# A copy of turned probabilities ahead of the norm's scalings, a norm's sums ahead of a low half, and five more rounded halves on ScalarE, in an attention and expert-layer kernel

## The chip, the cores and the metric
One core of one Trainium2 chip. The time is device time in microseconds (us) of one execution; for the kernel before it is the median of three runs. Engines are called PE (TensorE matmuls), PEld (TensorE's weight loads), DVE (VectorE), ACT (ScalarE), POOL (GpSimd) and SP (SyncE, here only a DMA queue).

## What is computed
128 sequences of 64 tokens with 128 features, x and a context of the same shape. A normalised x attends to the context (16 heads of 8 features, relu on all projections), the result is added to x; then a layer of 8 experts, of which each token takes the 4 with the largest routing weights.

```python
# x, ctx: (128, 64, 128)
qp = relu(layernorm(x) @ Wq.T); kp = relu(ctx @ Wk.T); vp = relu(ctx @ Wv.T)
A = softmax(8 ** -0.5 * einsum('bqhd,bkhd->bhqk', qh, kh))       # 16 heads of 8
x = x + einsum('bhqk,bkhd->bqhd', A, vh).reshape(B, N, 128)
y = layernorm(x)
w = softmax(y @ router_w); keep the 4 largest of 8, divide by their sum
h = gelu(einsum('bsd,edh->bseh', y, up_w))                       # up_w (8, 128, 512)
x = x + sum over e of w[e] * (h[e] @ down_w[e])                  # down_w (8, 512, 128)
```

## The kernel before
**Tiling.** The 8192 tokens go in G = 16 groups of 512 tokens (four pairs of sequences). Features lie on the partitions. Every fp32 product is made of three fp32r matmuls (`three`, L933 to L935): each operand is split into a rounded high half and a low half, and hi x hi, lo x hi and hi x lo are added up in PSUM.

**Staging.** A group passes three stages: `front` (context and first norm turned, K, V and Q projected and moved by DMA into block form), `back` (scores, softmax, AV, first residual, second norm, routing) and `experts` (32 units, 8 experts of 4 chunks of 128 hidden features). `by_group` writes the order of every engine by hand. Its step g has 32 slots; in each slot come experts of group g, front of group g+2 and back of group g+1, in that order. Ahead of step 0 lies a head in which front of groups 0 and 1 and back of group 0 run without experts. Steps 14 and 15 have no front, step 15 no back. Each engine's instructions keep their order; engines meet only through semaphores.

**An expert unit (slot s).** PE makes the up projection `up(s)` into p_u, which has two banks; ACT applies gelu from p_u into h_full (L616). The rounded half h_hi is made either by ACT with a second gelu from p_u (L621, slots in ACT_HI) or by DVE with a cast of h_full (L894, DVE_HI). The low half h_lo = h_full - h_hi is made by POOL (L525, POOL_LOW) or by DVE (L897, DVE_LOW). In slot s PE also runs the down projection `down(s - 3)`, which needs both halves of that unit. Since p_u has two banks, `up(s + 2)` waits for h_hi(s) where ACT makes it, and for h_full(s) else. Every fourth slot has a copy wb of the expert's weight (ACT, L600), a product with it (`weigh`, DVE, L872) and a sum (POOL, L515). ACT_HI holds the even slots but 12; POOL_LOW the odd slots below 25 but 19, and 0, 2, 4, 6, 10.

**Around the change.** NORM1 = 9: DVE takes the sums of the first norm (`moments`), POOL the root (`inv_root`, L461). XN1 = 12: DVE scales x into xn (`normalise`, four instructions, L687), which PE turns in slot 15 (L939). EXP = 12: ACT applies exp to the four pairs' probabilities. Slots 13 to 16: PE turns one pair each into the one buffer p_s (L1043), which DVE (pairs 0 and 1, `turned_out`, L743) or ACT (pairs 2 and 3, L584) copies to probsT; slots 14 to 17: AV matmuls (L1064), then DVE's `divide`. NORM2 = 18: the last statistics of the second norm, its sums (`spreads`), POOL's root; slot 19: scaling into xn; slot 22: PE turns it (L939), ACT and DVE make x_hi and x_lo; slot 24: routing logits (L1088, L1090). Slot 2 of the next step: PE turns the routing weights w_split (L1146).

`keep_busy(n)` is n transposes (L922) that nothing reads, put where PE would idle in the head.

Of the kernel before, what the change touches and what calls it, by code (L numbers as in the profile page):

```python
# [18 lines left out]
def build(nc, x, ctx_in, wq, wk, wv, router_w, up_w, down_w, out):  # L19
# [54 lines left out]
    NH = 4  # L74


    ACT_HI = [slot for slot in range(0, U, 2) if slot != EXP]
    DVE_HI = [slot for slot in range(U) if slot not in ACT_HI]
    POOL_LOW = [slot for slot in range(U) if (slot % 2 and slot < POWERS[0] and slot != 19) or slot in (0, 2, 4, 6, 10)]
    DVE_LOW = [slot for slot in range(U) if slot not in POOL_LOW]  # L80
# [6 lines left out]
    with ExitStack() as stack:  # L87
# [169 lines left out]
        def f32(ap):  # L257
            return ap.bitcast(F32)
# [89 lines left out]
        def begun(g, n=1):  # L348

            return not isinstance(g, int) or g >= n  # L350
# [93 lines left out]
        def _(pool):  # L444
# [16 lines left out]
                nc.gpsimd.tensor_tensor(rstd[:], var_eps[:], minus_half[:], ALU.pow).then_inc(rstd_ready[k], 1)  # L461

            def front(g, odd, slot):
                if slot == NORM1:
                    inv_root(g, 0)
                if slot == XN1 and not begun(g):

                    pool.wait_ge(xn_ready[0], 1)
                    nc.gpsimd.memset(v_rows[:], 0.0).then_inc(v_zeroed, 1)
                    pool.wait_ge(v_zeroed, 1)  # L470
                    for hp in range(2):
                        for r in range(PAIRS):
                            nc.gpsimd.memset(v_rows[SEQ * hp:SEQ * (hp + 1), r, :, hp, DH * T:], 1.0).then_inc(v_zeroed, 1)
                    pool.wait_ge(v_zeroed, 1 + 2 * PAIRS)

                    sel = raw_pick().rearrange("p (e m) -> p e m", e=E)
                    nc.gpsimd.memset(sel, 0.0).then_inc(pool_const, 1)
                    pool.wait_ge(pool_const, 6)
                    nc.gpsimd.affine_select(out=sel, in_=sel, compare_op=ALU.not_equal, fill=1.0, base=0,
                                            pattern=[[-1, E], [0, P]], channel_multiplier=1).then_inc(pool_const, 1)  # L480
                    pool.wait_ge(pool_const, 7)
                    nc.gpsimd.affine_select(out=sel, in_=sel, compare_op=ALU.not_equal, fill=1.0, base=-E,
                                            pattern=[[-1, E], [0, P]], channel_multiplier=1).then_inc(pool_const, 1)
                if g == 0 and slot == Q_OUT + 1 or g == 1 and slot == K_MOVE:

                    pool.wait_ge(q_hi_ready, g + 1)
                    pool.wait_ge(q_lo_ready, g + 1)
                    if g:
                        pool.wait_ge(scores_ready, PAIRS)
                    spread(nc.gpsimd, 1, q_rows_of, q_placed_by_pool)  # L490
# [139 lines left out]
        def _(dve):  # L630
# [60 lines left out]
            def front(g, odd, slot):  # L691
                if slot == NORM1:
                    dve.wait_ge(x_loaded, 16 * (g + 1))
                    moments(g, 0, x_in[:, odd])
                    if not begun(g):
                        split_projections()
                if slot == V_OUT and not begun(g):
                    split_router()
                if slot == XN1:
                    if begun(g, 2):  # L700

                        dve.wait_ge(x2_turned, g - 1)
                    elif begun(g):

                        dve.wait_ge(x_turned, g)
                    normalise(g, 0, x_in[:, odd])
                if slot == TURN_C:
                    dve.wait_ge(cT_hi_ready, g + 1)
                    nc.vector.tensor_tensor(cT_lo[:], p_t[:], f32(cT_hi[:]), ALU.subtract).then_inc(cT_lo_ready, 1)
                if slot == TURN_X:  # L710
                    dve.wait_ge(xT_hi_ready, g + 1)
                    nc.vector.tensor_tensor(xT_lo[:], x_bank(g), f32(xT_hi[:]), ALU.subtract).then_inc(xT_lo_ready, 1)
                if slot == K_OUT:
                    dve.wait_ge(k_hi_ready, g + 1)
                    for b in range(2):
                        i = nc.vector.scalar_tensor_tensor(
                            out=k_lo[:, b, :, :], in0=p_t[:].rearrange("p (r b k) -> p b r k", b=2, k=SEQ)[:, b, :, :],
                            scalar=0.0, in1=f32(k_hi[:, b, :, :]), op0=ALU.max, op1=ALU.subtract)
                    i.then_inc(k_lo_ready, 1)
                if slot == Q_OUT:  # L720

                    if begun(g):
                        dve.wait_ge(q_placed, q_moves(g))
                    if begun(g) and not begun(g, 3):
                        dve.wait_ge(q_placed_by_pool, SPREAD * g)
                    dve.wait_ge(q_made, g + 1)
                    by_half = x_bank(g).rearrange("p (r b k) -> p b r k", b=2, k=SEQ)
                    nc.vector.tensor_scalar(q_hi[:], by_half, 0.0, None, ALU.max).then_inc(q_hi_ready, 1)
                    dve.wait_ge(q_hi_ready, g + 1)
                    for b in range(2):  # L730
                        i = nc.vector.scalar_tensor_tensor(out=q_lo[:, b, :, :], in0=by_half[:, b, :, :], scalar=0.0,
                                                           in1=f32(q_hi[:, b, :, :]), op0=ALU.max, op1=ALU.subtract)
                    i.then_inc(q_lo_ready, 1)
                if slot == V_MOVE and not begun(g):
                    split_up()

            def turned_out(g, r):

                dve.wait_ge(turned, PAIRS * g + r + 1)
                if begun(g):  # L740

                    dve.wait_ge(av_done, PAIRS * g + r - 1)
                nc.vector.tensor_copy(probsT[:, r % 2].rearrange("p t m -> p (t m)"),  # L743
                                      pair_bank(g, r)[:].rearrange("p s m -> p (s m)")).then_inc(pT_ready, 1)

            def divide(g, r):
# [17 lines left out]
                                                inv[rows].unsqueeze(3).broadcast_to([SEQ, T, 2, DH]), ALU.mult)  # L764
                i.then_inc(o_read, 1)

            def back(g, odd, slot, beside):
                if slot == 0 and not begun(g):

# [12 lines left out]
                if slot == EXP:  # L782

                    turned_out(g, 0)
                    turned_out(g, 1)
                    divide(g, 0)
                    if not begun(g):
                        split_down(0)
# [15 lines left out]
                if slot == NORM2:  # L804
                    i.then_inc(ln_step[1], 1)
                    spreads(g, 1)
                if slot == NORM2 + 1:

                    dve.wait_ge(x_turned, g + 1 + beside)
                    normalise(g, 1, x1[:, odd])  # L810
# [71 lines left out]
            def experts(g, odd, slot):  # L882
                first = not begun(g)
                if slot % CH == 3:
                    if slot > CH:
                        weigh(g, slot // CH - 1)
                    elif not first:
                        weigh(g - 1, E - 1)
                dve.wait_ge(h_full_ready, U * g + slot + 1)
                if slot in DVE_HI:  # L890
                    if slot >= NH or not first:

                        dve.wait_ge(down_done, U * g + slot - NH + 1)
                    nc.vector.tensor_copy(h_hi[:, slot % NH, :], h_full[:, slot % NH, :]).then_inc(h_hi_dve, 1)  # L894
                if slot in DVE_LOW:
                    high_done(dve, g, slot)
                    nc.vector.tensor_tensor(h_lo[:, slot % NH, :], h_full[:, slot % NH, :], f32(h_hi[:, slot % NH, :]),  # L897
                                            ALU.subtract).then_inc(h_lo_dve, 1)
                if slot == OUT and not first:
                    residual(g - 1, 1 - odd)  # L900

# [16 lines left out]
        def _(pe):  # L918
# [38 lines left out]
            def front(g, odd, slot):  # L957
# [24 lines left out]
                    project_values(g, 0, PAIRS // 2)  # L982
                if slot == V_OUT:
                    project_values(g, PAIRS // 2 if begun(g, 2) else 0, PAIRS).then_inc(v_made, 1)
                if slot == TURN_X:

                    pe.wait_ge(xn_ready[0], g + 1)
                    if begun(g, 2):
                        pe.wait_ge(v_ready, g + 1)
                    elif begun(g):  # L990

                        pe.wait_ge(k_hi_ready, g + 1)
                        pe.wait_ge(k_lo_ready, g + 1)
                    turn(x_bank(g), xn).then_inc(x_turned, 1)
                    if not begun(g, 2):
                        keep_busy(8)
# [10 lines left out]
            def back(g, odd, slot, beside):  # L1007
                if slot < EXP and slot % SCORE_EVERY == SCORE_AT:
# [17 lines left out]
                                              k_rows[:, j, :, r, :], start=True, stop=True)  # L1026
                    mm.then_inc(scores_ready, 1)
                    if not begun(g) and r in (1, 2):
                        keep_busy(8 if r == 1 else 4, p_y[:, 1, 0:P])
                if EXP + 1 <= slot < EXP + 1 + PAIRS:  # L1030
                    r = slot - EXP - 1
                    if r == 0:
# [152 lines left out]
```

## Time and profile before
| | us |
|---|---|
| runs | 1154.07, 1149.01, 1144.27 |
| median | 1149.01 |
| profiled execution | 1144.68 |
| its span | 1142.9 |

The mean granted clock of PE was 0.987 of full over the span. The page of the profile tells the busy time of each engine, then groups of instructions by line (count, busy time, mean length, and the idle time of the engine just ahead of them with what released it), and the chain of work that ended last. Of the span about 100 us are the head and its way into step 0, then come steps of the same length, then about 50 us of experts alone. Busy times of PE are times in which a matmul was in the pipeline: two that follow each other overlap in the records, so the distance of their starts tells what the array spends on one.

### The profile page before, as it was taken

The page shows a single profiled execution, that of the slowest core. Times are in us where ns is not written, and L with a number is a line of the kernel's source. Part 1 is how long each engine was busy: PE and PEld are TensorE (multiplying, and loading weights), DVE is VectorE, ACT ScalarE, POOL GpSimd, SP SyncE. Part 2 cuts the span into 40 slices and gives each one's busy share as a digit, 9 for nine tenths or more (in the row PEclk, how much of TensorE's full clock was granted, in tenths as well). Part 3 has the DMA queues.
Part 4 walks back from the last instruction along what each step waited for, and adds up shares of the span by engine and source line. Part 5 has one row for each costly group of instructions (what it writes and reads, how often), then busy time and mean ns, then how long its engine had stood idle before and what let it go on. Part 6 is the DMA issues. An engine that isn't in the chain of part 4 may idle for free.

```text
span 1142.9 us, 18909 instructions
## 1 busy us (share of the span) xinstructions
PE 1109.3 (97%) x6107; PEld 926.3 (81%) x6107; DVE 958.0 (84%) x1939; ACT 687.9 (60%) x1111; POOL 691.3 (60%) x561
## 2 busy tenths in 40 slices
PE   4889999999999999999999999999999999999998
PEld 4778788887888888788887888888788888878876
DVE  6678888988889888888988888798888988887877
ACT  2336565666656656665666656566665656666564
POOL 6244665747657484755748566584765748476673
PEclk7899999999999999999999999999999999999999
DMA  8732714436362443625235361443636243350000
GB/s 170 135 72 38 60 30 49 39 54 58 47 52 29 52 45 47 65 38 49 34 54 51 46 64 26 51 38 56 56 47 50 32 56 40 48 46 11 1 10 10
DMA packets 131200, 55.97 MB, mean 49 GB/s; under 512 B 84384, under 2 KB 129824, under 8 KB 131104
## 3 DMA queue, kind: packets, MB, share of 16 engines
q1 hardware_dynamic: 129760, 53.18, 38.7%
q0 software_dynamic: 768, 1.07, 0.9%
q8 instruction: 51, 0.84, 0.3%
q10 hardware_dynamic: 576, 0.52, 0.3%
q14 instruction: 45, 0.37, 0.2%
HBM read 12.78 MB, written 4.19 MB: 15 GB/s over the span
## 4 chain that ended last, share of the span: by engine, by line
PE 89%; DVE 5%; SPq 2%; issue 2%; POOL 1%; DMA 1%; ACT 1%; DVEq 0%; POOLq 0%
PE p_u L933 11%; PE p_y L933 10%; PE p_u L935 10%; PE p_u L934 10%; PE p_y L935 10%; PE p_y L934 10%; PE p_m L1064 9%; PE p_s L1043 5%; PE p_s L1025 4%; PE p_y L1115 2%; PE p_t L939 2%; SPq L336 2%; PE p_t L935 1%; PE p_t L934 1%; PE p_t L933 1%
## 5 line engine op out<-in xcount | busy, mean ns | idle before, releaser
L525 POOL TENSOR_TENSOR h_lo<-h_full,h_hi 128x512 fp32r<-128x512 f32 x256 | 342.1, 1344 | 256.5 <-DVE h_hi L894 246.9
L616 ACT ACTIVATE h_full<-p_u 128x512 f32<-128x512 f32 x512 | 306.8, 599 | 309.1 <-PE p_u L935 298.0
L897 DVE TENSOR_TENSOR h_lo<-h_full,h_hi 128x512 fp32r<-128x512 f32 x256 | 225.0, 884 | 48.0 <-ACT h_hi L621 44.5
L933 PE MATMUL p_u<-x_hi,up_hi 128*128 128x512 f32 x512 | 215.6, 421 | 1.3 <-ACT h_hi L621 1.3
L933 PE MATMUL p_y<-h_hi,dn_hi 128*128 128x512 f32 x512 | 205.4, 401 | 1.7 <-POOL h_lo L525 0.6
L935 PE MATMUL p_u<-x_hi,up_lo 128*128 128x512 f32 x512 | 202.0, 395 | 0.0
L935 PE MATMUL p_y<-h_hi,dn_lo 128*128 128x512 f32 x512 | 201.8, 394 | 0.0
L934 PE MATMUL p_u<-x_lo,up_hi 128*128 128x512 f32 x512 | 201.4, 393 | 0.0
L934 PE MATMUL p_y<-h_lo,dn_hi 128*128 128x512 f32 x512 | 201.1, 393 | 0.0
L894 DVE CAST h_hi<-h_full 128x512 fp32r<-128x512 f32 x272 | 159.8, 588 | 22.3 <-ACT h_full L616 18.8
L621 ACT ACTIVATE h_hi<-p_u 128x512 fp32r<-128x512 f32 x240 | 143.1, 596 | 0.0
L515 POOL TENSOR_TENSOR acc<-acc,prod 128x512 f32<-128x512 f32 x94 | 133.5, 1421 | 2.5 <-DVE prod L872 2.5
L505 POOL TENSOR_TENSOR expert_p<-e_base,logits 128x8 f32<-128x8 f32 x60 | 110.9, 1866 | 28.7 <-DVE logits L823 28.7
L933 PEld LDWEIGHTS p_y<-h_hi,dn_hi 128*128 128x128 f32 x512 | 96.1, 188 | 36.3 <-issue 14.5
L1064 PEld LDWEIGHTS p_m<-v_rows,probsT 128*128 128x128 f32 x992 | 116.8, 192 | 1.5 <-DVE probsT L743 0.3
L1064 PE MATMUL p_m<-v_rows,probsT 128*128 128x36 f32 x992 | 117.0, 286 | 0.0
L935 PEld LDWEIGHTS p_y<-h_hi,dn_lo 128*128 128x128 f32 x512 | 96.1, 188 | 23.4
L935 PEld LDWEIGHTS p_u<-x_hi,up_lo 128*128 128x128 f32 x512 | 96.1, 188 | 22.8
L934 PEld LDWEIGHTS p_y<-h_lo,dn_hi 128*128 128x128 f32 x512 | 96.2, 188 | 21.1
L933 PEld LDWEIGHTS p_u<-x_hi,up_hi 128*128 128x128 f32 x512 | 97.0, 189 | 15.9 <-ACT h_hi L621 1.5
L934 PEld LDWEIGHTS p_u<-x_lo,up_hi 128*128 128x128 f32 x512 | 97.0, 190 | 14.1
L600 ACT COPY wb<-p_y 128x512 f32<-128x512 f32 x128 | 75.0, 586 | 34.1 <-PE p_y L1115 34.1
(153 smaller groups left out, 1618.3 us busy)
## 6 DMA issues: line engine op xcount, KB each, us to landing
k_rows<-k_hi SPq DMA_DIRECT2D x124, 64.0 KB
k_rows<-k_lo SPq DMA_DIRECT2D x124, 64.0 KB
q_rows<-q_hi SPq DMA_DIRECT2D x120, 64.0 KB
q_rows<-q_lo SPq DMA_DIRECT2D x120, 64.0 KB
x_in<-in_x_dram SPq DMA_DIRECT2D x16, 256.0 KB, 9.4
c_in<-in_ctx_dram SPq DMA_DIRECT2D x16, 256.0 KB, 9.2
v_rows<-v_sb SPq DMA_DIRECT2D x64, 64.0 KB, 5.5
out_dram<-c_in SPq DMA_DIRECT2D x16, 256.0 KB, 6.9
```

Of the source, the lines that this page charges most:

```text
L505: nc.gpsimd.tensor_tensor(expert_p[:, r, :], e_base[:], logits[:, r, :], ALU.pow).then_inc(powers, 1)
L515: nc.gpsimd.tensor_tensor(acc[:], acc[:] if e >= 2 else prod[:, 0, :], prod[:, e % 2, :], ALU.add).then_inc(acc_ready, 1)
L525: nc.gpsimd.tensor_tensor(h_lo[:, slot % NH, :], h_full[:, slot % NH, :], f32(h_hi[:, slot % NH, :]), ALU.subtract).then_inc(h_lo_pool, 1)
L600: nc.scalar.copy(wb[:], p_y[:, (e + 1) % 2, :]).then_inc(wb_ready, 1)
L616: nc.scalar.activation(h_full[:, slot % NH, :], p_u[:, slot % 2, :], ACT.Gelu_apprx_tanh).then_inc(h_full_ready, 1)
L621: nc.scalar.activation(h_hi[:, slot % NH, :], p_u[:, slot % 2, :], ACT.Gelu_apprx_tanh).then_inc(h_hi_act, 1)
L894: nc.vector.tensor_copy(h_hi[:, slot % NH, :], h_full[:, slot % NH, :]).then_inc(h_hi_dve, 1)
L897: nc.vector.tensor_tensor(h_lo[:, slot % NH, :], h_full[:, slot % NH, :], f32(h_hi[:, slot % NH, :]), ALU.subtract).then_inc(h_lo_dve, 1)
L933: nc.tensor.matmul(out, lhs_hi, rhs_hi, start=start, stop=False)
L934: nc.tensor.matmul(out, lhs_hi, rhs_lo, start=False, stop=False)
L935: return nc.tensor.matmul(out, lhs_lo, rhs_hi, start=False, stop=stop)
L1064: mm = nc.tensor.matmul(o_bank(g, r)[:, t * w:(t + 1) * w], probsT[:, r % 2, t, :], vr[:, :, :, t], start=True, stop=True)
```

## The change
Four parts:
1. In steps 0 to 13, `normalise` of the first norm is no longer called in `front` in slot 12, ahead of the two copies of turned pairs, but in `back`, between the copy of pair 0 and that of pair 1. POOL's root of the first norm moves from slot 9 to slot 10 for groups from 2 on.
2. In slot 18, DVE's h_lo (L897) comes behind the sums of the second norm and no longer ahead of the last statistics. The wait for h_full, which every slot had, now stands only where DVE reads it.
3. ACT_HI gains slots 9, 11, 19, 21 and 23: in these ACT makes h_hi with a second gelu, and DVE's cast goes.
4. In the head, `keep_busy` runs 11 and 9 transposes instead of 8 and 4 behind the scores of pairs 1 and 2 of group 0, and 8 new ones follow group 1's value projections.

```diff
-    ACT_HI = [slot for slot in range(0, U, 2) if slot != EXP]
+    ACT_HI = [slot for slot in range(U) if slot % 2 == 0 and slot != EXP or slot in (NORM1, NORM1 + 2, NORM2 + 1, NORM2 + 3, NORM2 + 5)]
...
-                if slot == NORM1:
+                if slot == (NORM1 + 1 if begun(g, 2) else NORM1):
                     inv_root(g, 0)
...
-                if slot == XN1:
-                    if begun(g, 2):
-
-                        dve.wait_ge(x2_turned, g - 1)
-                    elif begun(g):
+                if slot == XN1 and not begun(g, 2):
+                    if begun(g):
 
                         dve.wait_ge(x_turned, g)
                     normalise(g, 0, x_in[:, odd])
...
+            def low_half(g, slot):
+                dve.wait_ge(h_full_ready, U * g + slot + 1)
+                high_done(dve, g, slot)
+                nc.vector.tensor_tensor(h_lo[:, slot % NH, :], h_full[:, slot % NH, :], f32(h_hi[:, slot % NH, :]),
+                                        ALU.subtract).then_inc(h_lo_dve, 1)
+
...
                     turned_out(g, 0)
+                    if begun(g) and beside:
+
+                        dve.wait_ge(x2_turned, g)
+                        normalise(g + 1, 0, x_in[:, 1 - odd])
                     turned_out(g, 1)
                     divide(g, 0)
...
                     spreads(g, 1)
+                    if begun(g):
+                        low_half(g - 1, slot)
...
-                dve.wait_ge(h_full_ready, U * g + slot + 1)
                 if slot in DVE_HI:
+                    dve.wait_ge(h_full_ready, U * g + slot + 1)
...
-                if slot in DVE_LOW:
-                    high_done(dve, g, slot)
-                    nc.vector.tensor_tensor(h_lo[:, slot % NH, :], h_full[:, slot % NH, :], f32(h_hi[:, slot % NH, :]),
-                                            ALU.subtract).then_inc(h_lo_dve, 1)
+                if slot in DVE_LOW and (slot != NORM2 or g == G - 1):
+                    low_half(g, slot)
...
                     project_values(g, PAIRS // 2 if begun(g, 2) else 0, PAIRS).then_inc(v_made, 1)
+                    if g == 1:
+                        keep_busy(8, p_y[:, 1, 0:P])
...
-                        keep_busy(8 if r == 1 else 4, p_y[:, 1, 0:P])
+                        keep_busy(11 if r == 1 else 9, p_y[:, 1, 0:P])
```

## Rows read from the trace of the kernel before

**Rows 1.** Busy shares of the page: busy us, share of the span, instructions
```profile
PE 1109.3 (97%) x6107; PEld 926.3 (81%) x6107; DVE 958.0 (84%) x1939; ACT 687.9 (60%) x1111; POOL 691.3 (60%) x561
```
**Rows 2.** Busy time by stretch: length, engines, clock, DMA share, GB/s
```profile
core 0: us, PE busy (x) PEld busy (x) DVE busy (x) ACT busy (x) POOL busy (x), PEclk, DMA share, GB/s
...
40.00:50.00 10.00, 7.36 (x46) 6.70 (x46) 9.16 (x8) 3.84 (x4) 3.44 (x6) 0.76 0.81 191
...
506.00:574.00 68.00, 67.89 (x379) 56.78 (x378) 58.80 (x122) 42.70 (x71) 42.56 (x34) 1.00 0.43 49
```
**Rows 3.** The chain that ended last, in order of time: start, us, what
```profile
509.72 1.72 PE p_m L1064 x16
...
577.45 1.72 PE p_m L1064 x16
```
**Rows 4.** Who waited for whom, whole span: us in total, times, longest
```profile
PEld p_y L933 <- issue: 15.3, 34, 1.0
...
PEld p_t L939 <- DVE xn L687: 9.2, 16, 2.6
PEld p_m L1146 <- DVE w_split L860: 7.9, 16, 1.4
...
PEld p_s L1043 <- DVE probsT L743: 2.9, 15, 0.4
```
**Rows 5.** Timeline of PE, slots 21 and 22: start, us, instruction
```profile
595.90 0.40 PE L933 MATMUL p_u<-x_hi,up_hi 128*128 128x512 f32 x1
...
597.99 0.39 PE L935 MATMUL p_u<-x_hi,up_lo 128*128 128x512 f32 x1
598.39 0.47 PE L933 MATMUL p_y<-h_hi,dn_hi 128*128 128x512 f32 x1
598.70 0.39 PE L934 MATMUL p_y<-h_lo,dn_hi 128*128 128x512 f32 x1
...
599.33 0.66 PE L939 MATMUL p_t<-ident,xn 128*128 128x128 f32 x4
```
**Rows 6.** Timeline of PE, slots 13 and 14
```profile
573.24 1.06 PE L1043 MATMUL p_s<-ident,probs 128*128 128x128 f32 x8
...
576.04 0.27 PE L935 MATMUL p_t<-w_hi,cT_lo 128*128 128x128 f32 x1
576.36 1.09 PE L1043 MATMUL p_s<-ident,probs 128*128 128x128 f32 x8
```
**Rows 7.** Timeline of DVE, slot 12
```profile
573.67 1.49 DVE L687 TENSOR_SCALAR xn<-x_in,mean_var,rstd 128x128 f32<-128x128 f32 x4
575.09 1.21 DVE L743 COPY probsT<-p_s 128x1024 f32<-128x1024 f32 x1
```
**Rows 8.** Timeline of DVE, slots 18 to 25
```profile
593.82 0.69 DVE L897 TENSOR_TENSOR h_lo<-h_full,h_hi 128x512 fp32r<-128x512 f32 x1 [0.47 <-ACT h_hi L621]
...
596.43 1.82 DVE L897 TENSOR_TENSOR h_lo<-h_full,h_hi 128x512 fp32r<-128x512 f32 x1
...
605.30 0.43 DVE L894 CAST h_hi<-h_full 128x512 fp32r<-128x512 f32 x1 [1.05 <-ACT h_full L616]
```
**Rows 9.** Timeline of POOL, slots 17 to 20
```profile
593.10 0.46 POOL L497 TENSOR_TENSOR x<-x_in,att 128x128 f32<-128x128 f32 x1 [2.02 <-DVE att L763]
595.41 1.02 POOL L461 TENSOR_TENSOR rstd<-var_eps,minus_half 128x4 f32<-128x4 f32 x1 [1.85 <-DVE var_eps L682]
596.40 1.29 POOL L515 TENSOR_TENSOR acc<-acc,prod 128x512 f32<-128x512 f32 x1
```
**Rows 10.** Groups of instructions on the page: DVE's casts, busy, mean ns
```profile
L894 DVE CAST h_hi<-h_full 128x512 fp32r<-128x512 f32 x272 | 159.8, 588 | 22.3 <-ACT h_full L616 18.8
```
**Rows 11.** Timeline of ACT, slot 19
```profile
594.03 0.60 ACT L616 ACTIVATE h_full<-p_u 128x512 f32<-128x512 f32 x1 [0.31 <-PE p_u L935]
```
**Rows 12.** Timeline of PE, head
```profile
42.18 1.11 PE L1025 MATMUL p_s<-k_rows,q_rows 128*128 128x128 f32 x8 [0.99 <-DVE probs L780]
...
44.57 1.39 PE L1025 MATMUL p_u<-k_rows,q_rows 128*128 128x128 f32 x8 [0.82 <-DVE probs L780]
...
49.35 1.97 PE L1043 MATMUL p_s<-ident,probs 128*128 128x128 f32 x8 [0.83 <-DVE probs L780]
```

## The prediction
> **What bounds the kernel now.** I read the page's busy shares first [rows 1]: TensorE (PE) is busy 97% of the span, VectorE (DVE) 84%, ScalarE (ACT) and GpSimd (POOL) 60% each. Only what makes PE wait can be worth anything, and there is room for about 3% at most. The table by stretch comes next [rows 2]: about one step in the middle has PE busy for 67.89 of 68 us at the full clock (1.00, the 2.4 GHz level); 40 to 50 us has it busy for 7.36 of 10, at 0.76, so about half of that stretch at the 1.2 GHz level. The chain that ended last gives the period: the same sixteen AV matmuls start at 509.72 and at 577.45 us, 67.7 us apart [rows 3]. A busy PE hides short stops, because a record covers the pipeline behind it; so the third view is the list of waits, with the weight loads (PEld) taken apart [rows 4]. It has three repeated stops: 34 loads ahead of a down projection, idle for 0.45 us each, 16 ahead of the turn of xn (0.58), and 15 ahead of the transposes of the probabilities (0.19), released by DVE's copy of probsT.
>
> The timeline prices them on PE itself, by starts. Undisturbed 512-column matmuls start 0.23 us apart. From 597.99 to 598.39 it is 0.40, and to the next 0.31, since the weights had not been loaded ahead: 0.25 us lost. From 598.70 to 599.33 lies 0.63 where two matmuls need 0.46: 0.17 [rows 5]. The transposes of pair 1 start 0.32 after the matmul at 576.04, of a kind that needs 0.11 (eight transposes last 1.06 in all): 0.21 [rows 6]. In the code these are slot 22's down(19), which waits for h_lo of slot 19; slot 22's turn of xn; and slot 14's transposes, which need pair 0 copied out of p_s. Slot 24's down(21) is a fourth, of the first kind (two such a step make 30 of the 34 loads); I price it like the first, 0.25. So a step loses 0.67 us in slots 22 and 24, in 15 steps (every one that has an attention stage beside it), and 0.21 in slot 14, in the 14 steps that also have a front.
>
> **The change, part by part.**
>
> *Copy of pair 0 ahead of the norm's scalings.* DVE now does four scalings (573.67, 1.49 us), then the copy (575.09, 1.21, to 576.30) [rows 7]; the transposes start 0.06 later. Pair 0's transposes start at 573.24 and last 1.06, so p_s is full at 574.30 [rows 6]. Copied first, it is free at about 575.55, and PE wants it at 576.15: 0.6 us of cover. The scalings then run from 575.5 to 577.0, while DVE would otherwise wait for pair 1, which PE has transposed at 577.2 (576.36 and 1.09, less 0.21) [rows 6]. PE turns their result in slot 15, behind the AV matmuls of slot 14, which last to 579.2 [rows 3]. Gain 0.21 x 14 = 2.9 us. POOL's root one slot later costs nothing: it is needed at 575.5, and three slots lie between.
>
> *Second norm's sums ahead of h_lo(18).* DVE waits 0.47 us for ACT's h_hi(18) and subtracts until 594.51, and only then takes the last sums [rows 8]; POOL's root starts at 595.41 behind them, 0.9 us later, and takes 1.02 [rows 9]. x1 is there at 593.56 [rows 9], so the sums can start at 593.6; with the same 0.9 the root starts at 594.5 and rstd is there at 595.6 instead of 596.4. h_lo(18) ends near 595.2; its reader down(18) is PE's next work behind up(21), which starts at 595.90 and takes 0.7 [rows 5]: 1.4 us of cover.
>
> *Five more rounded halves on ACT (slots 9, 11, 19, 21, 23).* Each takes a cast from DVE (588 ns mean, 272 of them) [rows 10] and adds a gelu of 0.60 to ACT [rows 11]: 80 of each, so DVE loses 47 us (84% to 81%), ACT gains 48 (60% to 65%). The second gelu of a pair starts some 0.5 behind the first. h_full(19) starts at 594.03, so h_hi(19) is there at 595.1. DVE has then no casts in slots 19 and 21: it weighs until 595.8, has h_lo(19) at 596.5 where it now ends at 598.25 [rows 8], and the scalings, at the 1.49 of the row in [rows 7], at 598.0. PE's turn, moved up by what down(19) and it have lost, comes at 599.33 - 0.25 - 0.17 = 598.91. h_hi(21) is there at 597.9 (up(21) from 595.90 takes 0.9 with its tail, the two gelus 1.1), so POOL's h_lo(21), at the 1.3 of its like, is there at 599.3, two slots ahead of down(21). All three stops go: 0.67 x 15 = 10.1 us.
> The price is that p_u is freed later, since up(s+2) waits for h_hi(s) in these slots. The shortest cover of the new ones is slot 19's: 595.1 against up(21) at 595.90 [rows 5, 11], 0.8 us. I cost this at nothing; the bounds are 0 and the 0.25 that an existing stop costs, in each of five slots.
>
> *DVE and POOL in each other's way.* The h_lo at 596.43 took 1.82 us where the one at 593.82 took 0.69; POOL's add ran from 596.40 to 597.69, and DVE ended 0.56 after it [rows 8, 9]. After the change that add and the scalings can meet so. If POOL wins, the scalings end about 0.9 after 597.7, at 598.6, still 0.3 ahead of the turn. The Trainium skill (SBUF — State Buffer, section "SBUF: two separate sides") says that the pair of ports which DVE and POOL share is an exclusive lock, held for a whole instruction by whoever starts first. By that rule, the trace agrees, order alone decides; one lost race leaves the sum as it is, and a second would undo part of it (a rival below).
>
> *Fillers on PE in the head.* 3 and 5 more transposes stand behind the second and third pair's scores, in waits of 0.99 and 0.82 us [rows 12]; at 0.11 each they add 0.34 and 0.57 and stay hidden. Eight more stand behind the second group's value projections, ahead of transposes that start at 49.35 after 0.83 us of waiting for DVE. Here the clock decides: it is low around that row, whose eight transposes last 1.97 us, against 1.06 at the full clock [rows 6, 12]. If less idling keeps it up, the projections end earlier, the fillers take 0.9 and stay hidden, and DVE, which waits for the transposes, starts its copies 0.9 us earlier; I take 1.0, with a little of pair 1's. If it drops all the same, eight fillers begin at 48.5 and take about 1.8: they end 0.7 to 1.0 behind 49.35, and I put the loss at 0.8. I take the gain, as the two waits ahead of the drop shrink from 1.8 to 0.9 us. Ends: -1.0 and +0.8. With the head shifted, a stretch of low clock elsewhere may come or go; I price that like this one, 1.0 either way.
>
> **Sum.** 2.9 + 10.1 + 1.0 = 14.0 us. The profiled execution took 1144.68 us (span 1142.9); it would become 1130.7 (span 1128.9). It lies low among the runs shown (1144.27, 1149.01, 1154.07); the mean of the four is 1148.0, so the time that I predict is 1148.0 - 14.0 = 1134.0.
>
> **Rivals.**
> *The head's clock drops anyway.* The steady part gives 13.0 and the head takes 0.8: 1135.8. For it: it drops now with PE idle for less than half of the time before.
> *Part of the stops stays.* DVE loses the ports twice and the scalings still come last; half the gain: 1148.0 - 7.0 = 1141.0. For it: DVE's long rows in these slots [rows 7, 8]. Against it: each new arrival has 0.3 us or more of cover.
> *The wait only moves.* The transposes of the routing weights in slot 2 already wait for DVE's w_split, 16 times [rows 4]. If that chain did not come forward with PE, it would take the 10.1 back: 1148.0 - 3.9 = 1144.1. Against it: DVE waits 1.05 us for ACT at 605.30, ahead of that chain [rows 8], so it hangs on PE through ACT and comes forward too.
> *Slower: ACT is the last to free p_u.* From slot 18 to 24 all rounded halves are now on ACT. If it falls behind so far that each of the five new slots holds PE for 0.3 us, that is 5 x 16 x 0.3 = 24 against 13: 1148.0 + 11 = 1159. It decides from 0.16 us a slot. Against it: 0.8 us of cover [rows 5, 11], so ACT would have to be 1 us later than these rows.
>
> **How the numbers follow.** About 1%, 11.5 us, is what a measurement of this kernel can tell from no change. Chances: my forecast 0.42, the head's clock 0.25, part of the stops 0.20, the wait moved 0.08, slower 0.05. Faster by over 1% means below 1137.5. Runs lie up to 5 us from their middle, so some 0.8 of the first case fall below it, 0.65 of the second, 0.3 of the third: 0.34 + 0.16 + 0.06, or 0.57 with rounding up. Slower by over 1% has 0.05, the rest 0.38. Range: the low end is 1134.0 less 1.0 for the clock elsewhere and less a run's spread, with some margin: 1126. The high end takes in half the stops and the moved wait, with little spread: 1145.
>
> **What would show it.** A period of 66.8 us between the AV matmuls of two steps (67.7 now); the 34, 16 and 15 waits of the weight loads nearly gone; the copy of pair 0 right behind its transposes; 320 h_hi on ACT and 192 on DVE; var_eps of the second norm ahead of h_lo(18). In the head: clock 1.00 between 40 and 60 us, and, if not, transposes of pair 0 right behind the fillers. I am wrong if the period stays above 67.3, if up projections (p_u) begin to wait for ACT's h_hi, or if the wait for w_split grows.

## The result, and the profile after
The changed kernel took 1142.86 us (median of 15 runs, 1138.91 to 1148.08), the kernel before 1149.01 (15 runs, 1144.24 to 1157.02): a ratio of 0.9931 over all runs, 95% interval 0.9908 to 0.9955, or 7.9 us less (the medians alone differ by 6.2). The profiled execution took 1141.44 us, with a span of 1139.7: only 3.2 less than before.

The page's shares, and the stretches that answer to [rows 1, 2]:
```profile
PE 1099.2 (96%) x6123; PEld 928.3 (81%) x6123; DVE 953.4 (84%) x1859; ACT 723.1 (63%) x1191; POOL 691.5 (61%) x561
```
```profile
40.00:50.00 10.00, 8.68 (x75) 7.97 (x73) 8.65 (x8) 3.18 (x3) 2.15 (x4) 1.00 0.55 129
506.00:574.00 68.00, 67.46 (x378) 57.03 (x378) 59.01 (x116) 45.19 (x76) 42.29 (x33) 1.00 0.41 48
```
DVE has 80 instructions fewer and ACT 80 more, yet DVE's busy time fell by 4.6 us, not by 47: most of what the casts gave up came back as longer instructions (by DVE's groups, the second norm's scalings grew from 17.7 to 47.0 us in all, and `var_eps` from 5.6 to 20.6). In the head the clock is 1.00 where it was 0.76. From the chain that ended last, rows two steps apart that answer to [rows 3] (start, us, what):
```profile
243.39 1.72 PE p_m L1073 x16
...
378.28 1.72 PE p_m L1073 x16
```
That is 134.89 for two steps, a period of 67.45 where 66.8 was forecast (67.7 before). The steps gave 0.27 us each, 4.1 us over 15, not 13.0. The list of waits that answers to [rows 4] tells where the rest went (us in total, times, longest):
```profile
PEld p_t L946 <- DVE xn L687: 15.0, 16, 2.6
PEld p_m L1155 <- DVE w_split L869: 9.9, 16, 1.5
...
PEld p_y L940 <- issue: 2.5, 4, 1.0
...
PEld p_s L1052 <- DVE probsT L740: 0.4, 1, 0.4
```
The waits of the loads ahead of down projections fell from 34 to 4 and those for probsT from 15 to 1, as forecast. But the turn of xn waits longer (15.0 for 9.2 us), and so does that of w_split (9.9 for 7.9). Timeline of PE (start, us), the answer to [rows 5], with the routing turn of the next step's slot 2:
```profile
594.56 0.40 PE L940 MATMUL p_u<-x_hi,up_hi 128*128 128x512 f32 x1
...
597.34 0.39 PE L942 MATMUL p_y<-h_hi,dn_lo 128*128 128x512 f32 x1
598.12 0.66 PE L946 MATMUL p_t<-ident,xn 128*128 128x128 f32 x4 [0.39 <-DVE xn L687]
...
617.56 0.40 PE L942 MATMUL p_y<-h_hi,dn_lo 128*128 128x512 f32 x1
618.10 0.60 PE L1155 MATMUL p_m<-ident,w_split 128*16 128x128 f32 x4
```
597.34 to 598.12 is 0.78 where 0.23 is needed: a stop of 0.55, for 0.17 before. 617.56 to 618.10 is 0.54: 0.31, for 0.11 in the kernel before:
```profile
619.03 0.40 PE L935 MATMUL p_y<-h_hi,dn_lo 128*128 128x512 f32 x1
619.37 0.60 PE L1146 MATMUL p_m<-ident,w_split 128*16 128x128 f32 x4
```
The two growths, 0.38 and 0.20 us, take back most of what the other stops gave (0.20 ahead of pair 1's transposes, 0.25 and 0.26 ahead of the two down projections, 0.08 in the scores): 0.2 to 0.3 us a step is left. The timelines of DVE, POOL and ACT say why xn is late (they answer to [rows 8, 9, 11]):
```profile
593.07 0.69 DVE L767 TENSOR_TENSOR h_lo<-h_full,h_hi 128x512 fp32r<-128x512 f32 x1
593.79 0.69 DVE L881 TENSOR_TENSOR prod<-p_y,wb 128x512 f32<-128x512 f32 x1
594.40 0.68 DVE L767 TENSOR_TENSOR h_lo<-h_full,h_hi 128x512 fp32r<-128x512 f32 x1
595.00 3.06 DVE L687 TENSOR_SCALAR xn<-x,mean_var,rstd 128x128 f32<-128x128 f32 x4
```
```profile
593.24 1.40 POOL L461 TENSOR_TENSOR rstd<-var_eps,minus_half 128x4 f32<-128x4 f32 x1 [1.03 <-DVE var_eps L682]
594.61 1.62 POOL L515 TENSOR_TENSOR acc<-acc,prod 128x512 f32<-128x512 f32 x1
596.61 1.37 POOL L525 TENSOR_TENSOR h_lo<-h_full,h_hi 128x512 fp32r<-128x512 f32 x1 [0.38 <-ACT h_hi L621]
```
```profile
595.94 0.59 ACT L621 ACTIVATE h_hi<-p_u 128x512 fp32r<-128x512 f32 x1
```
The sums come ahead of h_lo(18), h_lo(19) follows at once, and the scalings start at 595.00, earlier than I had worked out. Then four of them take 3.06 us, in each of the 15 steps that have this norm beside experts. Two of the four are long, the first and the last; the two between them take 0.33 us each:
```profile
595.00 1.32 DVE L687 TENSOR_SCALAR xn<-x,mean_var,rstd 128x128 f32<-128x128 f32 x1
...
596.76 1.31 DVE L687 TENSOR_SCALAR xn<-x,mean_var,rstd 128x128 f32<-128x128 f32 x1
```
POOL's add runs to 596.23, and the first scaling ends 0.09 us behind it; POOL's h_lo(21) runs from 596.61 to 597.98, and the last scaling ends 0.09 behind that. ACT's h_hi(21), ready at 596.53, is what set POOL's h_lo(21) free.

### The profile page after: what moved, and what is told of

The parts are those of the page before. It is cut to its first block, busy times and chain, and to the rows that moved or that the text cites. A ratio compares the mean times of both kernels' runs of the same rounds, so it can differ in the third digit from the quotient of the medians.

```text
span 1139.7 us, 18894 instructions
## 1 busy us (share of the span) xinstructions
PE 1099.2 (96%) x6123; PEld 928.3 (81%) x6123; DVE 953.4 (84%) x1859; ACT 723.1 (63%) x1191; POOL 691.5 (61%) x561
## 4 chain that ended last, share of the span: by engine, by line
PE 65%; DVE 18%; issue 10%; POOL 2%; SPq 2%; ACT 1%; DMA 0%; DVEq 0%; POOLq 0%; ACTq 0%
PE p_m L1073 9%; PE p_u L940 7%; PE p_u L942 6%; PE p_u L941 6%; PE p_y L940 6%; PE p_y L942 6%; PE p_y L941 6%; PE p_s L1052 5%; PE p_s L1034 4%; DVE h_lo L767 3%; DVE xn L687 3%; PE p_t L946 2%; SPq L336 2%; DVE prod L881 2%; DVE w_sel L855 2%
## 5 line engine op out<-in xcount | busy, mean ns | idle before, releaser
L525 POOL TENSOR_TENSOR h_lo<-h_full,h_hi 128x512 fp32r<-128x512 f32 x256 | 338.0, 1328 | 239.9 <-DVE h_hi L903 151.7
L767 DVE TENSOR_TENSOR h_lo<-h_full,h_hi 128x512 fp32r<-128x512 f32 x256 | 218.4, 863 | 52.1 <-ACT h_hi L621 43.6
L621 ACT ACTIVATE h_hi<-p_u 128x512 fp32r<-128x512 f32 x320 | 190.5, 595 | 0.0
L505 POOL TENSOR_TENSOR expert_p<-e_base,logits 128x8 f32<-128x8 f32 x60 | 110.9, 1866 | 40.5 <-DVE logits L832 40.5
L903 DVE CAST h_hi<-h_full 128x512 fp32r<-128x512 f32 x192 | 114.0, 594 | 9.6 <-ACT h_full L616 7.7
```

Source lines behind the costliest of these rows:

```text
L505: nc.gpsimd.tensor_tensor(expert_p[:, r, :], e_base[:], logits[:, r, :], ALU.pow).then_inc(powers, 1)
L525: nc.gpsimd.tensor_tensor(h_lo[:, slot % NH, :], h_full[:, slot % NH, :], f32(h_hi[:, slot % NH, :]), ALU.subtract).then_inc(h_lo_pool, 1)
L621: nc.scalar.activation(h_hi[:, slot % NH, :], p_u[:, slot % 2, :], ACT.Gelu_apprx_tanh).then_inc(h_hi_act, 1)
```

## The experiments
Periods are of AV matmuls (or turns of w_split) some steps apart in each trace. Within a trace they differ by a few hundredths of a us, but for single longer steps (one of 68.07 in the kernel before), which are left aside. Two runs of one kernel give 66.63 and 66.64, while whole executions of a kernel spread by 6 to 17 us.

**Slot 21's cast back on VectorE.**
```diff
-    ... or slot in (NORM1, NORM1 + 2, NORM2 + 1, NORM2 + 3, NORM2 + 5)]
+    ... or slot in (NORM1, NORM1 + 2, NORM2 + 1, NORM2 + 5)]
```


> The changed kernel with slot 21 taken out of ACT_HI again (DVE casts it, behind the scalings of the second norm). Theory A (two lost races for the ports): in the changed kernel the four scalings take 3.06 us because POOL's add (594.61 to 596.23) and then POOL's h_lo(21) (from 596.61, ready only because ScalarE now makes h_hi(21) early) each hold the ports. With the cast back on VectorE, h_lo(21) can't start before the scalings end: they take about 2.3 us, end near 597.2 on that time scale, and the 0.55 us stop ahead of the turn of xn goes. Period 66.9 us (67.46 in the changed kernel), time about 8 us below the changed kernel, ratio to before about 0.986. Rival B (the scalings are late because the root or the sums are late, or the stop only moves to the next reader): period stays at 67.3 to 67.5, ratio 0.993.

1134.47 us (median of six runs), ratio 0.988 (0.9849 to 0.9911). DVE, then POOL:
```profile
587.38 2.08 DVE L687 TENSOR_SCALAR xn<-x,mean_var,rstd 128x128 f32<-128x128 f32 x4
589.39 0.68 DVE L767 TENSOR_TENSOR h_lo<-h_full,h_hi 128x512 fp32r<-128x512 f32 x1
589.99 0.41 DVE L903 CAST h_hi<-h_full 128x512 fp32r<-128x512 f32 x1
```
```profile
587.00 1.61 POOL L515 TENSOR_TENSOR acc<-acc,prod 128x512 f32<-128x512 f32 x1
590.48 1.30 POOL L525 TENSOR_TENSOR h_lo<-h_full,h_hi 128x512 fp32r<-128x512 f32 x1 [1.87 <-DVE h_hi L903]
```
PE's rows (turns of w_split, one step apart) give the period, 66.80:
```profile
609.85 0.61 PE L1155 MATMUL p_m<-ident,w_split 128*16 128x128 f32 x4
...
676.65 0.61 PE L1155 MATMUL p_m<-ident,w_split 128*16 128x128 f32 x4
```
One of the two collisions is left, the scalings are 1 us shorter, and the steady stop ahead of the turn is gone. Taking one rounded half off ACT again is worth 0.65 us a step, where the whole change had given 0.27. Compared matmul by matmul, the gain lies at the turn of xn alone (0.78 us between the starts became 0.23). Over 15 steps that would be 9.7 us; the ratios of the two kernels give 5.9, with intervals that just meet and leave room for both.

**The low half of slot 21 on VectorE, h_hi(21) still on ScalarE.**
```diff
-    ... slot < POWERS[0] and slot != 19) ...
+    ... slot < POWERS[0] and slot not in (19, NORM2 + 3)) ...
```


> The changed kernel, ScalarE still makes h_hi(21), but the low half of slot 21 is VectorE's and not POOL's. Theory A (POOL's h_lo(21) holds the ports during the scalings): scalings 2.3 us or less, the stop ahead of the turn of xn gone, period 66.9 to 67.0, as with the cast moved back. Rival B (it is ScalarE's early h_hi(21) or its load that matters, not POOL's instruction): scalings still 3 us, period 67.4.

One execution, 1131.50 us. Scalings 2.08 us again, POOL free from 590.27 to 594.10, period 66.81:
```profile
589.03 2.08 DVE L687 TENSOR_SCALAR xn<-x,mean_var,rstd 128x128 f32<-128x128 f32 x4
```
```profile
588.65 1.62 POOL L515 TENSOR_TENSOR acc<-acc,prod 128x512 f32<-128x512 f32 x1
594.10 1.28 POOL L525 TENSOR_TENSOR h_lo<-h_full,h_hi 128x512 fp32r<-128x512 f32 x1 [3.83 <-ACT h_hi L621]
```
ACT's work is that of the changed kernel here. So it is neither ACT's load nor its early half that holds up the norm, but POOL's instruction that the early half sets free.

**No second wait between a cast and its subtraction.**
```diff
             def low_half(g, slot):
-                dve.wait_ge(h_full_ready, U * g + slot + 1)
+                if slot not in DVE_HI:
+                    dve.wait_ge(h_full_ready, U * g + slot + 1)
```


> The changed kernel, but the low half waits for h_full only in slots where VectorE does not cast itself. Theory A: the second wait between a cast and its subtraction costs 0.07 us each time (start to start 0.53 us where it was 0.46), three to four times in the stretch that ends with w_split, and that is the growth of the stop ahead of the turn of the routing weights from 0.11 to 0.31 us. Starts 0.46 apart again, stop 0.1, period 67.26, about 3 us less than the changed kernel, ratio about 0.990. Rival B: w_split comes late because POOL's add holds up h_lo(24) (1.66 us, 0.94 before): the stop stays at 0.3 and the period at 67.46.

1138.63 us, ratio 0.992 (0.9887 to 0.9952), period 67.24. The changed kernel's DVE, and then this one's:
```profile
603.83 0.43 DVE L903 CAST h_hi<-h_full 128x512 fp32r<-128x512 f32 x1
604.36 0.69 DVE L767 TENSOR_TENSOR h_lo<-h_full,h_hi 128x512 fp32r<-128x512 f32 x1
```
```profile
597.06 1.66 DVE L768 TENSOR_TENSOR h_lo<-h_full,h_hi 128x512 fp32r<-128x512 f32 x1 [1.37 <-ACT h_hi L621]
598.79 0.43 DVE L904 CAST h_hi<-h_full 128x512 fp32r<-128x512 f32 x1
599.25 0.69 DVE L768 TENSOR_TENSOR h_lo<-h_full,h_hi 128x512 fp32r<-128x512 f32 x1
```
0.46 for 0.53 us between the starts of the cast and its subtraction, four times in slots 25, 27, 29 and 31, where DVE works without a pause towards w_split. The period falls by 0.21, although h_lo(24) still takes 1.66: the rival's cause is there and costs nothing.

**Both.**


> Both edits together: slot 21's cast back on VectorE, and no second wait behind a cast. If the two causes are apart, the period is 67.46 - 0.55 - 0.20 = 66.7 us, 11 us below the changed kernel over 15 steps, ratio to before about 0.983. If one stop only covers the other, it is 66.9 or more.

1130.13 us, ratio 0.9832 (0.9797 to 0.9868), period 66.63 (506.66 to 573.29 for the first AV matmuls). The two gains add up (67.45 - 0.65 - 0.21 = 66.59). None of the priced stops is left: in two steps set beside those of the kernel before, each of these distances is 0.23 or 0.11 again. A second time, beside later runs:

> The version with both mends a second time, beside the three others on the same chip, so that they can be compared: period 66.6 us, ratio 0.983 as in its first run; its head in the trace shows once more whether the clock stays up between the first scores and the first AV matmuls.

1132.18 us, ratio 0.9823 (0.9769 to 0.9878), period 66.64. This version beats both kernels: the intervals of its ratios (0.9797 to 0.9868, 0.9769 to 0.9878) end below that of the changed kernel (0.9908 to 0.9955).

**Each part alone, on the kernel before.**


> The kernel before with the first part alone (pair 0's copy ahead of the scalings, POOL's root one slot later). By the prediction's own step: the stop of 0.21 us ahead of pair 1's transposes goes, the other three stay, period 67.72 - 0.21 to 0.25, so about 67.5 us. A rival would have the later scalings or the later root make a new stop in slot 15: period 67.7 or more.

> The kernel before with the second part alone (second norm's sums ahead of the low half of slot 18). The sums come 1.1 us earlier, but VectorE still has the cast and the low half of slot 19 ahead of the scalings, and POOL's add, which now starts at once behind the weighted product, holds up that low half: the turn of xn comes 0.3 us earlier at the most. Period 67.4 to 67.7 us; the waits of both down projections stay. A rival, by the step as predicted, has the whole stop ahead of the turn gone: the 0.17 us and nothing else, 67.55, with xn ready over 0.5 us earlier.

> The kernel before with the third part alone (five more rounded halves on ScalarE). Both stops ahead of down projections go (0.5 us), but POOL's add and its h_lo(21) now run one behind the other over the scalings, and the root comes later than in the full change: the stop ahead of the turn of xn grows to 0.6 to 1.0 us. Period 67.6 to 68.1, no gain or a small loss. A rival, in which the ports don't matter, has all three stops smaller and a period of 67.1.

One execution each: 1145.02, 1143.60 and 1147.34 us; periods 67.43, 67.40 and 67.70. The first part gives its 0.28. The second gives 0.31, but not where I had looked for it. POOL's add still holds up h_lo(19) (1.67 us), yet the chain is early enough that the stop ahead of down(19) is gone, which I had expected to stay: 34 waits of loads are now 20. Of the stop of 0.17 ahead of the turn, 0.11 is left (600.14 to 600.48):
```profile
PEld p_y L937 <- issue: 9.3, 20, 1.0
```
```profile
600.14 0.40 PE L939 MATMUL p_y<-h_hi,dn_lo 128*128 128x512 f32 x1
600.48 0.66 PE L943 MATMUL p_t<-ident,xn 128*128 128x128 f32 x4
```
The third gives nothing: the 34 waits of loads fall to 4, and those for xn grow from 9.2 to 18.6 us (a stop of 0.79 ahead of the turn for 0.17), with the same long row on DVE as in the changed kernel:
```profile
599.55 3.07 DVE L687 TENSOR_SCALAR xn<-x,mean_var,rstd 128x128 f32<-128x128 f32 x4
```

**The third part left out, or cut to slot 19** (both without the second wait).
```diff
+    ACT_HI = [slot for slot in range(0, U, 2) if slot != EXP]                 # left out
+    ... or slot == NORM2 + 1]                                                 # slot 19 alone
```


> The changed kernel without its third part (ACT_HI as before), and with no second wait behind a cast. If the first two parts add up as they measured alone (67.43 and 67.40 against 67.71 us a step), the period is 67.1, shorter than the changed kernel's 67.46: the five rounded halves cost more than they gave. The stop ahead of down(21) of 0.2 to 0.3 us stays, as VectorE casts in slot 21 behind the scalings and the low half of slot 19. Ratio about 0.987 to 0.990. A rival, in which the third part is needed for the others' gain: 67.4 or more.

> As before that, but with one of the five rounded halves on ScalarE, slot 19's, ahead of the scalings on VectorE; slots 9, 11, 21 and 23 are VectorE's casts. If slot 19 alone is what the scalings need, and slot 21 alone is what lets POOL in between, the period is that of the version with both mends, 66.6 us, and no stop is left; ratio 0.983. If slots 9, 11 or 23 matter too, it is 66.8 or more, with a stop in slot 12 to 14 or 24 to 26.

Left out: 1134.75 us, ratio 0.9844 (0.9784 to 0.9904), period 66.99, with a stop ahead of down(21) as expected (0.21, and 0.08 behind its first matmul). So the third part as it was made costs 0.25 us a step (67.24 with it, both without the second wait), and with slot 21 taken out of it it gives 0.36 (66.63). Slot 19 alone: 1137.96 us, ratio 0.9889 (0.9835 to 0.9944), period 67.33, where I expected 66.6. My guess that the other slots do not matter is wrong. The stop is now ahead of w_split (waits), and DVE and POOL show where it begins:
```profile
PEld p_m L1156 <- DVE w_split L870: 18.3, 16, 1.9
```
```profile
602.02 0.41 DVE L904 CAST h_hi<-h_full 128x512 fp32r<-128x512 f32 x1
602.42 0.69 DVE L768 TENSOR_TENSOR h_lo<-h_full,h_hi 128x512 fp32r<-128x512 f32 x1
604.16 0.43 DVE L904 CAST h_hi<-h_full 128x512 fp32r<-128x512 f32 x1 [1.05 <-ACT h_full L616]
604.63 1.67 DVE L768 TENSOR_TENSOR h_lo<-h_full,h_hi 128x512 fp32r<-128x512 f32 x1
```
```profile
602.51 1.76 POOL L525 TENSOR_TENSOR h_lo<-h_full,h_hi 128x512 fp32r<-128x512 f32 x1 [2.16 <-DVE h_hi L904]
604.23 1.52 POOL L515 TENSOR_TENSOR acc<-acc,prod 128x512 f32<-128x512 f32 x1
```
With slot 23's cast on DVE, POOL's h_lo(23) starts late, its add falls to 604.23, and DVE's h_lo(25) (604.63), the first of the row without a pause, takes 1.67 for 0.69. So slot 23's half on ACT is, by these rows, what keeps the add out of the way. Slots 9 and 11 were not tried by themselves; but step beside step, this kernel's PE loses time against the best version at that one place only, ahead of w_split (0.68 us), and none in slots 9 to 16.

**The head's fillers.**


> The kernel before with the head's fillers alone. Period unchanged at 67.7 us. From the first scores of group 0 to its first AV matmuls 13.3 us, as in the changed kernel, where the kernel before has 14.3 with its clock low over that stretch. Time 1 us less than before if that is all, ratio 0.999; up to 3 us less (0.997) if the kept clock also spares later stretches of low clock. A rival: the fillers only take time, ratio 1.000 or more, with the clock dropping as before.

> The version with both mends, but with the head's fillers as in the kernel before. Period 66.6 us as with the new fillers. From the first scores of group 0 to its first AV matmuls 14.0 to 14.5 us (13.3 to 13.4 with the new ones), with the clock low somewhere between. If the fillers are worth 1 us, ratio 0.984; if they are worth the 4 us that they gave on the kernel before, 0.987.

Alone on the kernel before: 1145.79 us, ratio 0.9964 (0.9939 to 0.9989), 4.1 us less. Taken out of the best version: 1136.42, ratio 0.9858 (0.9797 to 0.9919), 4 us more than that version beside it, with intervals that overlap, and a ratio between the 0.984 and 0.987 that I had set apart. From the first scores to the first AV matmuls the nine traces with the new fillers have 13.3 to 13.4 us, and the granted clock never changes in between; the five with the old ones have 14.0 to 14.5, and it falls in each. That is 1.0 us. The rest of the 4 us comes with a long stretch of low clock later in the head. It is seen in the last kernel, by stretch, first with the old fillers (the best version without the new ones), then with the new (on the kernel before):
```profile
50.00:60.00 10.00, 9.75 (x46) 9.55 (x46) 6.95 (x6) 7.33 (x9) 6.07 (x8) 0.50 0.59 88
60.00:70.00 10.00, 10.00 (x50) 10.00 (x49) 4.83 (x11) 2.03 (x3) 2.97 (x2) 0.50 0.64 85
70.00:80.00 10.00, 10.00 (x49) 10.00 (x49) 5.85 (x23) 0.00 (x0) 2.98 (x3) 0.50 0.64 119
```
```profile
50.00:60.00 10.00, 9.55 (x88) 9.32 (x86) 8.44 (x18) 6.34 (x9) 5.07 (x6) 1.00 0.74 82
60.00:70.00 10.00, 7.37 (x63) 6.84 (x63) 6.87 (x23) 0.58 (x1) 2.87 (x3) 1.00 0.57 106
70.00:80.00 10.00, 7.73 (x35) 5.92 (x34) 8.24 (x19) 6.00 (x11) 3.82 (x4) 0.83 0.44 75
```
The clock that fell at 49.5 us stayed low for 30.8 us there. Of the five traces with the old fillers only this one shows it, but the mean granted clock of every execution tells how often it comes. This one has 0.974; the four others, with 3.4 to 6.9 us of low clock at a time in that part, have 0.985 to 0.987. With the old fillers 49 such means are on record: 20 lie from 0.973 to 0.980, 29 at 0.984 or more. With the new ones 63 are, and none lies below 0.984. Beside the run with the new fillers alone (mean 1146.0 us), the kernel before had 9 executions of the lower kind, with a mean of 1153.3 us, and 8 of the other, with 1147.3. So its mean would be 9/17 x 6.0 = 3.2 us lower without the lower kind, and the other kind is 1.3 us above the new fillers: 4.5 us between the means, for the 4.1 of the ratio. The best version without the new fillers shows the same: three executions of the lower kind, 1139.8 us, and three of the other, 1130.6, for 1131.2 with them. That the lower mean is always this one stretch is an inference from one trace; which of the three places of fillers does it was not tried.

## Why the prediction was right or wrong
The time lies in the range, 8.9 us above the forecast, and the change is faster by less than 1%. That it lies in the range is partly luck, by two errors of opposite sign: the steps gave 4.1 us where I had 13.0, and the head about 4 where I had 1.0. Two of my three signs of being wrong came: the period stayed above 67.3 (67.45), and the wait for w_split grew (7.9 to 9.9 us).

- **What bounds the kernel, and the four stops**: right. PE bounds it, short stops hidden in busy time were all there was to win, and the best version, in which they are gone, has 66.6 us a step where I had reckoned with 66.8. The difference is 0.08 us in the scores and some hundredths behind the stops, which I had not priced.
- **Copy of pair 0 first**: right, 0.28 us a step for the 0.21 forecast. The copy starts at 573.24, right behind its transposes, and the scalings take 1.10 us where I had allowed 1.49.
- **Sums ahead of h_lo(18)**: right that it brings the root forward. What that is worth I had put down to the wrong part: alone it takes the stop ahead of down(19) away (0.25 us), which I had credited to the rounded halves, and 0.06 to 0.09 of the 0.17 ahead of the turn.
- **Five more halves on ACT**: the step that failed, "All three stops go". Two of the three went. The third, ahead of the turn of xn, grew from 0.17 to 0.55 us. I had POOL's h_lo(21) start with ACT's half at 597.9 and counted only that it would be early for down(21). For the case that POOL's add wins I had the scalings end at 598.6, and I did not lay the two over each other. The collision that I did consider, with POOL's add, came; the second loss, which I named as what would undo part of the sum, came in each step, caused by the change's own third part. As a rival I gave it 0.20, and a loss of 7 us; it took 0.65 us a step, 9.7 us by the periods.
- **The wait only moves**: a small part of that rival happened, by another cause. DVE's chain did come forward with PE, but the refactored low half has a second semaphore wait, 0.07 us a time, four times: 0.2 us a step, 3 us. The diff shows it; I read it as a wait that moves and did not price it.
- **ACT last to free p_u**: did not happen. No up projection waits for ACT in the changed kernel's waits, so the cover of 0.8 us held.
- **Ports**: 1.62 us of add cost the scalings 1 us, add and h_lo(21) together 2 us, and each held scaling ends 0.09 us behind POOL's instruction. The rule of the Trainium skill (SBUF — State Buffer, "SBUF: two separate sides"), that whoever starts first holds the shared pair for the whole instruction, fits these rows; what I made of it was wrong. It does not fit POOL's powers (L461, L505), and there the measurement decides: a subtraction that starts at 606.01, inside the first of three of them, takes the 0.69 us that it takes alone:
```profile
605.90 5.30 POOL L505 TENSOR_TENSOR expert_p<-e_base,logits 128x8 f32<-128x8 f32 x3 [2.70 <-DVE logits L832]
606.01 0.69 DVE L767 TENSOR_TENSOR h_lo<-h_full,h_hi 128x512 fp32r<-128x512 f32 x1 [0.19 <-ACT h_hi L621]
```
- **Head**: the clock stays up as forecast, and the traces show the 1.0 us between scores and AV matmuls. By the runs the fillers give 4.1 us (1.3 to 7.0). The term that I had too small is the stretch of low clock elsewhere, which I priced at 1.0 either way: with the old fillers it costs about 6 us in half of the executions beside that run. So the sum 14.0 was 13.0 + 1.0, and the measured 7.9 is 4.1 from the steps and, by the run with the fillers alone, about 4 from the head.
- **Profiled execution**: its 3.2 us hide this. Its head reached the first scores 1.7 us later than before (40.02 for 38.32), in a stretch that the change leaves alone, with the clock low until 39.4 us.

## What to carry to other kernels
Where two engines share a path, an instruction that becomes ready earlier is not free: lay the new start times of both engines over each other, above all where the early work is not urgent and the other engine's is. Here, moving one half off a free engine again, or giving its follower to the other engine, was worth more in each step (0.65 us) than the whole change (0.27). And when a helper is cut out of a loop, count its waits: 0.07 us each is 3 us where an engine works without a pause towards something that TensorE waits for.

## What the runs showed that I had not expected
With the old fillers and the best version's steps, the granted clock fell at 49.5 us and rose only at 80.3. From 54.6 us until it rose PE started one matmul or transpose behind the other, 0.21 us apart (0.11 at the full clock), and was busy for 9.75 to 10.00 of each 10 us. So a PE that worked without a pause did not by itself bring the clock back in these 25 us; why not, the record does not show. And the busy time of DVE hardly shrank with its work: 80 casts of 588 ns went, and 4.6 us of busy time.
